# Reordering the first tiles of a key and value projection, cutting a maximum into parts, and loading two small inputs at the start

### Which function is being tuned?

```python
# x: 8 x 64 x 512, ctx_2048: 8 x 1601 x 512 (12808 context rows)
x = x + L0_xattn(layernorm(x), ctx, ctx, ...)   # energies, softmax, renorm over the queries, weighted sum, conv, batch norm
x = x + L0_attn(layernorm(x), ...)              # causal self-attention over the batch axis, 16 heads
x = x + L0_ffn(layernorm(x), ...)               # 8 experts, top 2
x = x + L1_xattn(layernorm(x), ctx, ...)        # quantised cross-attention
...
# in L1_xattn, independent of x:
kv = (cond @ Wkv + bkv).reshape(1, -1, 2, H, hd)
k, v = (kv[:, :, 0], kv[:, :, 1])
k = _fq_sym(k, axis=-1)       # scale: largest |k| of each row and head, / 127
v = _fq_sym(v, axis=2)        # scale: largest |v| of each column over all 12808 rows, / 127
```

### What does the change do?

- The values' bias and the second context load (tiles 2 and 3) are issued before x. Tiles 1, 2 and 3 are cast right after the value weights, tile 4 after the key weights (before: tile 1, then tile 2). TensorE projects four tiles ahead of x's transposes, where it did three.
- VectorE's maximum over a group's values runs in four parts of two head pairs, one an event, after the bias sum of that event and not before it; the last two groups keep it whole.
- The weighted sum waits for the group of weights that its own tiles lie in, and not for all four.
- The own-row selector and the causal bias are loaded at the beginning, into the end of the common area, and not at the start of the self-attention.
- Two placements: the cast ahead is made before the batch norm's last step in one event, and the last block of keys is quantised one event earlier on VectorE.

```diff
-    FIRST = 3
+    FIRST = 5
+    MAX_WHOLE = 2
@@ KeysValues.__init__
+        self.own, self.causal = carve(env.common[:, env.common.shape[1] - NT * C - B:], (NT, C), (B,))
@@ sync_begin, sync_more
             if c == 0:
                 self.load(sp, 0)
+        sp.dma_start(self.bv[:], bcast_rows(self.env.ins["L1_xattn_bkv"][D:2 * D], P)).then_inc(self.bias_loaded, 16)
+        self.load(sp, 1)
 
     def sync_more(self, sp):
-        ins = self.env.ins
-        sp.dma_start(self.bv[:], bcast_rows(ins["L1_xattn_bkv"][D:2 * D], P)).then_inc(self.bias_loaded, 16)
-        self.load(sp, 1)
@@ scalar_begin
-                if (n, c) in ((0, 0), (0, ND - 1), (1, ND - 1)):
-                    self.scalar_split(act, 0 if (n, c) == (0, 0) else 1 + n)
+                for t in {(0, 0): (0,), (0, ND - 1): (1, 2, 3), (1, ND - 1): (4,)}.get((n, c), ()):
+                    self.scalar_split(act, t)
@@ vector
-        t = j - 1
-        if 0 <= t < KT and t == self.group(t // self.GT)[-1]:
...
+        for g, pairs, last in self.maxima_at(j):
+            self.vector_max(dve, j, g, pairs, last)
+
+    def maxima_at(self, j):
+
+        t, whole = j - 1, [(g, slice(0, NP), True) for g in range(self.GROUPS - self.MAX_WHOLE, self.GROUPS) if self.group(g)[-1] == j - 1]
+        g, part = t // self.GT - 1, t % self.GT + 1
+        if part == self.GT:
+            g, part = g + 1, 0
+        n = NP // self.GT
+        return whole + ([(g, slice(part * n, (part + 1) * n), part == self.GT - 1)] if 0 <= g < self.GROUPS - self.MAX_WHOLE else [])
+
+    def vector_max(self, dve, j, g, pairs, last):
...
+        self.st(nc.vector.tensor_reduce(top.rearrange("p (a d) -> p a d", d=2 * HD), self.vt[g % 2][0:n, pairs, 0:k, :].rearrange("p a t d -> p a d t"), X,
+                                        ALU.max, apply_absolute_value=True))
+        most = nc.vector.tensor_tensor(acc, acc, top, ALU.max)
+        if last:
+            most.then_inc(self.v_maxed, 1)
@@ batch_cross_attention
-        WARM = 10
+        WARM, AHEAD_OF_TOKENS = 10, 4
@@ sync
+            sp.dma_start(kv.own[:], ins["own_rows"].rearrange("(i p) n -> p i n", p=P)).then_inc(kv.own_loaded, 16)
+            sp.dma_start(kv.causal[:], bcast_rows(ins["causal_bias"], P)).then_inc(kv.own_loaded, 16)
@@ output
-                if c == 0:
-                    pe.wait_ge(renormed, NG * (i + 1))
-                    if i:
-                        pe.wait_ge(conv_done, i)
+                pe.wait_ge(renormed, NG * i + CX[c][-1] // TB + 1)
+                if c == 0 and i:
+                    pe.wait_ge(conv_done, i)
@@ tensor
-            for j in range(DELAY + 1):
+            for j in range(AHEAD_OF_TOKENS):
                 kv.tensor(pe, j)
@@ scalar
+                early = (PAIRS - 1, NORM_AT + 3) in steps(j)
+                if early:
+                    kv.scalar_split(act, j + kv.AHEAD)
@@ vector
             kv.vector_begin(dve)
+            kv.vector(dve, 0)
             dve.wait_ge(x_loaded, 16)
...
-            kv.vector(dve, 0)
+            kv.vector(dve, 1)
             kv.vector_weights(dve, 0, kv.wk_ready)
@@ batch_self_attention
-            sp.dma_start(own[:], ins["own_rows"].rearrange("(i p) n -> p i n", p=P)).then_inc(small_loaded, 16)
-            sp.dma_start(cbias[:], bcast_rows(ins["causal_bias"], P)).then_inc(small_loaded, 16)
...
                     pe.wait_ge(small_loaded, 32)
+                    pe.wait_ge(*before)
@@ quantised_queries, vector
-                kv.vector(dve, j)
+                if j != LAST_KEYS:
+                    kv.vector(dve, j)
+                if j == LAST_KEYS - 1:
+                    kv.vector(dve, LAST_KEYS)
```

More of the change, by code:

```diff
@@ L283, in __init__ @@
         self.k_bias_loaded = sem("k_bias_loaded")
+        self.own_loaded = sem("own_loaded")
         self.k_stored = [env.nc.alloc_semaphore(f"kv_k_stored{i}") for i in range(self.KB)]
@@ L449, in scalar_begin, with scalar @@
                 self.env.nc.scalar.copy(self.w_hi[:, c, f], self.w_raw[:, c, f]).then_inc(self.w_hi_ready, 1)
-                if (n, c) in ((0, 0), (0, ND - 1), (1, ND - 1)):
-                    self.scalar_split(act, 0 if (n, c) == (0, 0) else 1 + n)
-    def scalar(self, act, j):
+                for t in {(0, 0): (0,), (0, ND - 1): (1, 2, 3), (1, ND - 1): (4,)}.get((n, c), ()):
+                    self.scalar_split(act, t)
+    def scalar(self, act, j, split=True):
         nc = self.env.nc
@@ L464, in scalar @@
             last.then_inc(self.k_out, 1)
-        if self.FIRST <= j + self.AHEAD < KT:
+        if split and self.FIRST <= j + self.AHEAD < KT:
             self.scalar_split(act, j + self.AHEAD)
@@ L557, in vector @@
                                     self.bv[0:n, :].rearrange("p (a d) -> p a d", a=NP), ALU.add).then_inc(self.v_ready, 1)
+        for g, pairs, last in self.maxima_at(j):
[8 more added lines that the diff above has]
+    def vector_max(self, dve, j, g, pairs, last):
+        nc, t = self.env.nc, self.group(g)[-1]
+        n, k = self.rows(t), len(self.group(g))
+        dve.wait_ge(self.v_ready, t + 1)
+        dve.wait_ge(self.v_maxed, g + 1)
+        if self.keys_before(j):
+            dve.wait_ge(self.kn_ready, self.keys_before(j))
+        cols = slice(pairs.start * 2 * HD, pairs.stop * 2 * HD)
+        top, acc = self.vtop[0:n, cols], self.vacc[0:n, cols]
+        self.st(nc.vector.tensor_reduce(top.rearrange("p (a d) -> p a d", d=2 * HD), self.vt[g % 2][0:n, pairs, 0:k, :].rearrange("p a t d -> p a d t"), X,
[3 more added lines that the diff above has]
+            most.then_inc(self.v_maxed, 1)
 def batch_cross_attention(env, kv, events):
@@ L733, in tensor @@
                     attention_step(i, k)
-                if j > DELAY:
+                if j >= AHEAD_OF_TOKENS:
                     kv.tensor(pe, j)
@@ L790, in scalar @@
             for j in events:
+                early = (PAIRS - 1, NORM_AT + 3) in steps(j)
+                if early:
+                    kv.scalar_split(act, j + kv.AHEAD)
                 for i, k in steps(j):
                     attention_step(i, k)
-                kv.scalar(act, j)
+                kv.scalar(act, j, split=not early)
         def gpsimd(pool):
@@ L898, in vector @@
                     attention_step(i, k)
-                if j:
+                if j > 1:
                     kv.vector(dve, j)
@@ L925, in batch_self_attention @@
         x = env.x_all
-        own = sb("own_rows", [P, NT, C])
-        cbias = sb("causal_bias", [P, B])
+        own, cbias, small_loaded = kv.own, kv.causal, kv.own_loaded
         stats, mv, var, std = sb("stats", [P, NT, 6]), sb("mv", [P, NT, 2]), sb("var", [P, NT]), sb("std", [P, NT])
@@ L934, in batch_self_attention @@
         oT = sb("oT", [P, ND, C])
-        w_loaded, wo_loaded, small_loaded = sem("w_loaded"), sem("wo_loaded"), sem("small_loaded")
+        w_loaded, wo_loaded = sem("w_loaded"), sem("wo_loaded")
         var_ready, std_ready, nx_ready, nxT_full, nxT_ready = (sem(n) for n in ("var_ready", "std_ready", "nx_ready", "nxT_full", "nxT_ready"))
@@ L1403, in quantised_queries @@
         EARLY_EVENTS, PER_RANGE = 4, loads.RANGE // (2 * BANK)
+        LAST_KEYS = max(j for j in range(kv.EVENTS) if kv.blocks_at(j)) + 1
         norm = OwnNorm(env, ctx, "ca")
```

### What does the profiler show before the change?

How to read it: one execution, slowest core, us unless ns; L and a number is a source line. 1 busy time by engine, 2 the same in 40 slices (tenths; PEclk the granted TensorE clock), 3 DMA queues, 4 the chain that set the end, 5 groups by cost and what they waited for, 6 DMA issues and landing times. The chain is left out here.

```text
span 1284.6 us, 17703 instructions; the slowest of 8 cores (1261.1 to 1284.6 us)
## 1 busy us (share of the span) xinstructions
PE 1183.3 (92%) x6483; PEld 769.5 (60%) x6483; DVE 944.9 (74%) x1709; ACT 528.3 (41%) x832; POOL 421.0 (33%) x356
## 2 busy tenths in 40 slices
PE   5999999999989997999799999979999988877788
PEld 4675675665756785747566656654555554356652
DVE  4587697686886888647877656978999974777841
ACT  3253342343432342323243323326999993631011
POOL 2243232233332342222233323313766661141200
PEclk8999999999998887899899999979999999998989
DMA  9888868969546337322479982649889869987000
GB/s 252 272 248 257 247 201 254 271 204 278 172 131 205 99 99 233 100 74 67 119 227 324 311 272 66 217 135 285 291 283 289 284 189 346 334 246 210 1 1 5
DMA packets 154373, 259.99 MB, mean 202 GB/s; under 512 B 17640, under 2 KB 78184, under 8 KB 154160
## 3 DMA queue, kind: packets, MB, share of 16 engines
q1 hardware_dynamic: 133840, 207.04, 53.2%
q10 hardware_dynamic: 20448, 51.83, 12.6%
HBM read 206.24 MB, written 52.59 MB: 201 GB/s over the span
## 5 line engine op out<-in xcount | busy, mean ns | idle before, releaser
L480 POOL TENSOR_TENSOR kv_ctxT_lo<-kv_ctxT,kv_ctxT_hi 128x512 fp32r<-128x512 f32 (+1 forms) x101 | 130.8, 1295 | 503.8 <-ACT kv_ctxT_hi L442 503.8
L463 ACT ACTIVATE kv_keys<-banks,kv_k_bias 128x512 f32<-128x512 f32 (+1 forms) x104 | 69.7, 673 | 396.0 <-PE banks L420 388.1
L409 PE MATMUL banks<-kv_w_hi,kv_ctxT_hi 128*128 128x512 f32 x404 | 174.2, 431 | 12.1 <-POOL kv_ctxT_lo L480 8.1
L420 PE MATMUL banks<-kv_ctxT_hi,kv_w_hi 128*128 128x512 f32 (+1 forms) x416 | 165.0, 397 | 0.0
L409 PE MATMUL banks<-kv_w_lo,kv_ctxT_hi 128*128 128x512 f32 x404 | 164.7, 408 | 0.0
L420 PE MATMUL banks<-kv_ctxT_lo,kv_w_hi 128*128 128x512 f32 (+1 forms) x416 | 164.5, 395 | 0.0
L420 PE MATMUL banks<-kv_ctxT_hi,kv_w_lo 128*128 128x512 f32 (+1 forms) x416 | 164.4, 395 | 0.0
L409 PE MATMUL banks<-kv_w_hi,kv_ctxT_lo 128*128 128x512 f32 x404 | 164.1, 406 | 0.0
L494 POOL TENSOR_TENSOR kv_keys<-kv_keys,kv_over_scale 128x512 f32<-128x512 f32 (+1 forms) x101 | 133.5, 1323 | 91.6 <-ACT kv_keys L472 91.6
L1597 PE MATMUL banks<-common 64*128 64x512 f32 (+1 forms) x416 | 118.8, 638 | 9.1 <-DVE common L1626 4.5
L409 PEld LDWEIGHTS banks<-kv_w_hi,kv_ctxT_hi 128*128 128x128 f32 x404 | 79.5, 197 | 67.2 <-issue 43.0
(11 more groups left out here) (404 smaller groups left out, 2038.2 us busy)
## 6 DMA issues: line engine op xcount, KB each, us to landing
kv_ctxT<-ctxT SPq DMA_DIRECT2D x50, 512.0 KB, 8.5
v_d<-kv_values SPq DMA_DIRECT2D x25, 1024.0 KB, 6.0
k_d<-kv_keys SPq DMA_DIRECT2D x200, 128.0 KB, 5.4
common<-ctxT SPq DMA_DIRECT2D x24, 1024.0 KB, 12.3
common<-ctx ACTq DMA_DIRECT2D x48, 512.0 KB
common<-k_d SPq DMA_DIRECT2D x44, 512.0 KB, 5.7
ca_values<-v_d ACTq DMA_DIRECT2D x24, 544.0 KB, 5.5
common<-L_ffn_Wg SPq DMA_DIRECT2D x8, 1024.0 KB, 9.7
```

The lines of the kernel that those rows point to most:

```text
L409: last = self.env.nc.tensor.matmul(bank[0:self.rows(j), :], a[:, c, cols], b[:, c, D:2 * D], start=c == 0 and m == 0, stop=c == ND - 1 and ...
L420: last = self.env.nc.tensor.matmul(self.kbank[i % 2][:, n * w:(n + 1) * w], a[:, c, part * P:(part + 1) * P], x[:, c, 0:w], start=c == 0 a ...
L463: last = nc.scalar.activation(self.kb[i % self.KB][:, cols], self.kbank[i % 2][:, cols], ACT.Identity, bias=self.bk[:, part:part + 1])
L480: self.env.nc.gpsimd.tensor_tensor(self.c_lo[g % 2][:, :, cols], self.raw[n % self.RAW][:, :, self.in_load(t)], self.c_hi[g % 2][:, :, col ...
```

### What were the times without the change?

| | before |
|---|---|
| median of 3 runs | 1298.35 us (1292.29 to 1303.29) |
| the profiled execution | 1286.4 us, span of the slowest core 1284.6 us |
| spans of the eight cores | 1261.1 to 1284.6 us |
| TensorE, VectorE, ScalarE, GpSimd busy | 92%, 74%, 41%, 33% |
| DMA | 259.99 MB, mean 202 GB/s |
| granted TensorE clock, mean of a core | 0.948 to 0.974 of full speed |

### What was predicted before the run?

TensorE was taken as the limit in the first 840 us, so only ending its waits pays. Gains 2.8 + 7 + 2 + 4, some 16 us, less 4, took 1298.35 to 1286 us, range 1275 to 1297.

### What happened to the run time?

The kernel now needs 1.0% less time.

Over 22 runs of each kernel the changed one took 1290.43 us in the median (1270.92 to 1404.82) and the kernel before 1293.86 us (1279.04 to 1403.78); the medians differ by 3.4 us. In many runs the cores of part of the chip are held at a lower TensorE clock and take longer (12 of these 22 of the changed kernel); the ratio of the runs without that is 0.9895, with a 95% interval of 0.9858 to 0.9933. By it the change is worth 13.6 us (1293.86 x 0.0105), between 8.7 and 18.4 us, and the interval does not decide whether that is more or less than 1%.

The account below looks back on a forecast made before the run.

Parts of the forecast that it names:

- Own rows: Start of the self-attention, 499.10 us: two small loads made at the beginning save 6 us of TensorE's wait, about 1 for clock.
- The wait per group: At the weighted sum: waiting per group of weights gives back most of TensorE's 5.6 us wait, counted as 4 us.
- The maximum in parts: VectorE's maximum over values: parts remove TensorE's 3.9 us wait, partly passed on to the self-attention's VectorE chain; gain 2 us.
- scenario for a slower kernel: At 600 to 640 us: additional short VectorE instructions, some 24 us in all, hold back keys and values; ends about 1305 us.
- The early tiles: At the start: tiles 2 and 3 fill TensorE's 5.80 us hole; one more tile before the context-block stop, about 2.8 us.
- The deduction of 4 us: Off the summed gain of some 16 us: 4 us TensorE loses again at a lower granted clock and at later waits.

### Why was the prediction right in its time and in which terms it was wrong?

The prediction was 1286 us, a gain of 12.4 us, with a range from 1275 to 1297; the ratio of 0.9895 puts the time at 1284.7 us on the same base. The time came out of a sum in which several terms were off and made up for each other, so that it came so close is in part luck.

Spans of cores are compared below among cores of one mean granted clock: 0.96 of full speed or more, called the full clock, or 0.94 to 0.96 on one chip where hardly any core reached that. Time is also measured from one key block to another, by the starts of ScalarE's 104 copies of them: blocks 12 to 54 are about 130 to 455 us, blocks 57 to 60 the start of the self-attention.

**The main cause.** Two waits of TensorE were taken off its path, each in a stretch where no other wait took its place in full: 7.30 us for two small loads at the start of the self-attention, and 5.6 us, 4.5 of them in one piece, for renormalised weights that the weighted sum did not need yet. With the two small loads alone moved to the beginning the kernel took 1319.86 us against 1331.6 (1274.6 against 1284.4 by cores of one clock), and with them put back the changed kernel took 1330.93. With the waits per group alone the full-clock cores took 1262.8 us against 1271.2. With both and nothing else they took 1255.9, 15.3 us less. The whole change gains less than that because its maximum in parts costs time. On one chip the changed kernel with the maximum put back in one piece ahead of the sum took 1316.16 us against 1323.43, and by cores of one clock 1270.0 against 1273.7. With the maximum in one piece behind the sum the full-clock cores took 1256.0 us against 1263.9, on different chips. So the cost is 3.7 to 7.9 us.

**Own rows: the mechanism was right and the size, 7 us, nearly.** The term was 6 us for the wait and 1 for the clock. Blocks 57 to 60 went from 34.2 to 24.8 us, 9.4 us, with the loads alone moved. The part that was too small is the clock: behind the wait of 7.30 us the eight matmuls took 5.52 us, behind one of 4.98 us in another run 6.57 us, and 3.65 us without a wait, so 1.9 to 2.9 us and not 1.

**The wait per group: sized at 4 us, measured at 8.4.** The sum took the row of the waits (5.6 us) and discounted it, for fear that the time would pass to other waits. With the waits per group alone only 0.7 us passed on, to a context load. What the sum lacked is again the clock: from 350 to 400 us, where the longest of these waits (4.5 us) lay, core 1 had a granted clock of 0.93 and did 194 matmuls, and without the wait 1.00 and 218. Blocks 12 to 54 became 8 us shorter (323.7 to 315.7).

**The maximum in parts: a gain of 2 us was counted, and it cost 3.7 to 7.9.** This is the step with the wrong sign. The prediction took away a 3.9 us wait for values and had the additional instructions only in its scenario for a slower kernel, with some 24 us of VectorE. They took 52.6 us. Nor did the wait go: the one of 3.87 us at 605 us (core 3) vanished, one of 3.97 us came at 474 us, and TensorE's waits for values grew from 5.6 to 7.0 us. Beside the changed kernel with the maximum in one piece ahead of the sum the parts did shorten these waits, from 12.9 to 8.5 us on core 3, and it was the slower one all the same. Alone on the kernel before, the parts made it 10.0 us slower on full-clock cores. As the traces read, half of that came through the old wait for all four groups of weights, 12.7 us in four waits on core 1 against 5.6 before: blocks 12 to 54 took 328.7 us against 323.7, and the changed kernel is spared it.

Nor did most of the cost land where the scenario had it, between 600 and 640 us: key blocks 66 to 75, around the end of the self-attention, took 74.9 us with the parts alone and 72.1 before. In the changed kernel more arose before 140 us: on its cores 2 to 5 key block 12 started at 136.0 us in the mean, at 131.4 with the maximum in one piece after the sum, and at 130.6 in the kernel before. There ScalarE, which waits for VectorE's keys, issued a context load at 108.75 us on core 3, and at 104.68 with the maximum in one piece, and TensorE then stood 3.12 us for the transfer. That chain through ScalarE's queue is read from the traces and was not tested by itself.

**The 10.9 us wait at the end of the self-attention looked like the price of the parts and is not.** It was 2.8 us before. It is 8.9 us with the maximum whole but behind the sum, and that kernel's full-clock cores took 1256.0 us. As the traces read, VectorE is the limit of that stretch in either kernel, and TensorE, which no longer stops 3.87 us for values in between, stops once at the end.

**The early tiles: 2.8 us counted, nothing found.** The hole of 5.80 us at the start, where TensorE stood for tile 2, closed, but on core 3 two waits for context blocks, 2.10 and 1.76 us, became one of 6.01; the first key block starts at 42.7 us against 43.3 in the mean of eight cores, and by block 12 nothing is left. With early tiles, own rows early, waits per group and the maximum in one piece a full-clock core took 14.4 us less than before (1256.0 against 1270.4), without early tiles 15.3 us less on another chip (1255.9 against 1271.2). The prediction had named the cause (a transfer in a stretch with the DMA engines 0.97 busy) and still gave one tile of gain.

**The deduction of 4 us** for a lower clock and later waits was a guess in the right direction, though what it made up for was the cost of the parts: without the waits the clock gave time back.

Put together, own rows are worth 6.9 us (1262.8 - 1255.9) to 9.8 us (1284.4 - 1274.6), the waits per group 8.4, and the maximum costs 3.7 to 7.9: a gain of some 7 to 15 us. The ratio says 13.6 with 8.7 as its lower end, and on one chip the changed kernel's cores of one clock took 10.7 us less than before (1273.7 against 1284.4). The cores that drop to a lower clock, below, add to the spread; how far the change itself causes such drops was not settled. Nor was the part behind block 75 examined: in the kernel with own rows and waits per group four cores took 625 to 629 us from there to the end, where it was 621 to 631 before, and four took 635 to 639; one of these waited 2.9 and 3.5 us there for loads of weights.

### What carries over to other kernels?

A small load at the start of a stage costs its latency and then the lower clock behind it; if its data is known from the start, it belongs there. The price of a TensorE wait in these traces is the row of the waits plus what the matmuls behind it take longer, so read both: behind waits of 7.30 and 4.98 us eight matmuls took 1.9 and 2.9 us more, and behind one of 3.12 us (at 123.82 us, core 3) 3.50 us where they otherwise took 1.94. When a long instruction is to be cut into parts, count each part with its fixed time and with what the engine next to it does to it: here four parts took 41% more of VectorE than one (181.4 / 128.8), and for the 3.9 us wait that they removed one of 4.0 us came at another place. A gain in a stretch that transfers fill has to be shown at the end of that stretch, not at the hole that it closes.

### What did the runs show of the hardware?

**A short two-input VectorE instruction waits for GpSimd.** The maximum's TENSOR_TENSOR over 128 x 128 took from 0.29 to 1.24 us in one kernel: of the 98 below, the 35 that ran beside no GpSimd instruction took 0.29 us (one, of another size, 0.69), the other 63 1.21 us in the median (instructions with this tile on core 3 after the change: least, median and most, in ns):

```profile
L572 DVE TENSOR_TENSOR vmax<-vmax,kv_over_inv x98: 291/798/1236, 52.3 to 827.0; 128x128 f32<-128x128 f32 x96, 128x512 f32<-128x512 f32 x1, 8x512 f32<-8x512 f32 x1
```

The timelines of VectorE and of GpSimd around one of them:

```profile
596.79 1.03 DVE L570 TENSOR_REDUCE kv_over_inv<-kv_values 128x128 f32<-128x512 f32 x1
597.85 1.23 DVE L572 TENSOR_TENSOR vmax<-vmax,kv_over_inv 128x128 f32<-128x128 f32 x1
...
597.67 1.27 POOL L496 TENSOR_TENSOR kv_keys<-kv_keys,kv_over_scale 128x512 f32<-128x512 f32 x1 [5.88 <-ACT kv_keys L474]
```

The VectorE instruction starts while GpSimd's runs and ends at 599.08, 0.14 us after GpSimd's end at 598.94; the TENSOR_REDUCE with one input beside them keeps to 1.03. In one piece, before, the same operation takes 0.69 us where no GpSimd instruction runs beside it:

```profile
368.05 0.69 DVE L549 TENSOR_TENSOR vmax<-vmax,kv_over_inv 128x512 f32<-128x512 f32 x1
```

Cutting the work in four cut a piece's own time from 0.69 to 0.29 us only, so that four take 1.16, and each of the four can meet the wait for GpSimd. The Trainium skill, "SBUF — State Buffer", section "SBUF: two separate sides", calls the ports that the two engines share "an exclusive lock, not a bandwidth split", which a VectorE instruction with two SBUF inputs and a GpSimd one take in turn, each for the whole instruction. The trace agrees: 0.29 us alone and 1.23 us behind a GpSimd instruction.

**Lower clocks come in pairs of cores and may cost more than the change.** In the changed kernel's first profile cores 0, 1, 6 and 7 had a granted clock of 0.81 from 60 to 140 us, while cores 2 to 5 had 1.00 from 60 to 100 us (core 0):

```profile
60.00:100.00 40.00, 40.00 (x170) 31.65 (x167) 32.83 (x58) 17.57 (x27) 14.61 (x12) 0.81 0.77 216
100.00:140.00 40.00, 40.00 (x152) 24.15 (x151) 28.07 (x49) 10.69 (x18) 10.13 (x8) 0.81 0.75 210
```

On one chip a core of the kernel before was at a mean of 0.96 or more in 18 of 56 cases and in another 26 at 0.94 to 0.96, where it took 15.7 us longer (1286.9 against 1271.2); of the kernel with own rows and waits per group all 32 were at 0.96 or more. As the time is that of the slowest of eight cores, this is how a kernel that is 15.3 us shorter on each core at the full clock had a median some 28 us under the shortest run of the kernel before (1265.1 against 1292.95 us). The Trainium skill, "TensorE: Matmul & The Clock Gate", section "Seeing it yourself", has a peak-current limiter that takes a whole die to 13/16 of the clock; the level agrees with the 0.81 here, while here cores of one die differed (0 and 1 at 0.81, 2 and 3 at 1.00). Four runs don't settle whether the shorter kernel is throttled less.
